# Two row tiles' softmax taken by column halves, earlier, with the row sums from a column of ones, on eight Trainium2 cores

## The chip, the cores and the metric

The kernel runs on all 8 cores of one Trainium2 chip, each core on its own batch element, with no traffic between cores. The metric is the device time in microseconds (us) of the slowest core. A core has TensorE (PE; PEld is its weight load), VectorE (DVE), ScalarE (ACT), GpSimd (POOL) and SyncE (SP), which here only issues DMAs. Each engine runs its own queue in order, and engines meet at semaphores.

## The reference, cut to what matters

```python
# x (8, 1024, 256), adj (1024, 1024) of 0 and 1
h = maximum(layernorm(x), 0)
mi, mj = h @ Wi.T, h @ Wj.T
x = x + deg[:, None] * (mi + b) + adj @ mj       # deg: row sums of adj
h = maximum(layernorm(x), 0)
hh = h @ W1                                       # (1024, 128)
e = leaky_relu((hh @ a0) + (hh @ a1).T, 0.2)      # (1024, 1024), one row per node
e = e + -1e9 * (1 - adj)
x = x + concatenate([softmax(e) @ hh, hh], -1)
```

## The kernel before, in words

A core holds its 1024 rows as T = 8 row tiles of 128. Nothing schedules the work but the order in which each engine's block is written; that order and the semaphores are the whole plan.

First layer: after the first layernorm and the linear map (until about 22.7 us), `neighbours(t)` on TensorE adds up 8 source tiles j for row tile t, two matmuls for each j. VectorE takes each result: `first_layer` (multiply by the degree, add to x), `stats2` and `center2` (the second layernorm's sums, and the subtraction of the mean). For the last two row tiles (COUNTED) the degree is counted by ScalarE (`count_neighbours`), so `add_mi` does most of the addition ahead and `add_neighbours` the rest. GpSimd raises the variance to the power -0.5 (`inverse_deviation`). `attention_sums(0)` and `(1)` on VectorE form the two columns of `wa` that give the node's own and its neighbours' score (the semaphore `wa_sums`).

Second layer, by row tile: `transpose2` (TensorE), `hi2` (relu on ScalarE), `attention_rows` (TensorE; the first of them waits for `wa_sums`), `hh_copy` (ScalarE) gives `hh`, whose extra columns are the two scores. `spread_n` (TensorE) spreads the neighbours' score of the 8 tiles along the 1024 columns of `n_bc`; no full row of scores exists before the last tile's `hh`.

Attention, by row tile t, in four row buffers: `leaky` (ScalarE, leaky relu of `n_bc` plus the own score), the masked scores with their row extreme (VectorE, `score_rows`, one instruction and a read of its accumulator), `exponent` (ScalarE), `transpose_p` (8 transposes on TensorE into two PSUM banks), `copy_pT` (VectorE, for odd tiles the first half by ScalarE's `copy_pT_half`), `attend` (8 fp32 matmuls, each run as two instructions), `result` (VectorE), and the store. Tile 0 alone has its leaky relu, scores and exponential cut at column 512, with one maximum for both. Before TensorE's first `transpose_p`, `keep_warm` runs 11 matmuls without use.

Masks: the adjacency tiles are turned into 0 or -1e9 by ScalarE (tiles 0, 1), VectorE (3) and GpSimd (4, 6, 7, 5, 2), the last in turn with `inverse_deviation`.

## Time and profile before

| | |
|---|---|
| median of 3 runs | 76.78 us (76.66 to 77.13) |
| the profiled execution | 77.06 us, of which the slowest core's span is 74.9 us |
| spans of the 8 cores | 72.9 to 74.9 us |
| granted TensorE clock | 0.997 to 1.000 of full speed (mean of each core) |
| busy share of the span | PE 89%, DVE 70%, ACT 65%, POOL 42% |

The profile is of one execution, on its slowest core (core 6); times in it count from that core's first instruction. A row of the timeline is: start, duration, engine, line, operation, output <- input with shape, and in brackets the idle time of the engine ahead of it and what ended that. Neighbouring rows overlap where an engine is pipelined, so the step from one start to the next is often shorter than the duration. Matmul ends are modelled; the chain of waits gives TensorE's steps between starts instead.

### The profile page before, as it was taken

The numbers are of one execution on the slowest core, as the hardware profiler recorded it, in microseconds if no ns is written. First come the engines' busy times: TensorE is split into PE (matmuls) and PEld (weight loads), VectorE is DVE, ScalarE is ACT, GpSimd is POOL, SyncE is SP. The second block draws the span as 40 slices with busy tenths as digits, with TensorE's granted clock in tenths as the row PEclk, the third lists the DMA queues.
The fourth block names the chain that finished last, engine by engine and source line by source line (L and its number), as shares of the span: only waits on it lengthen the run. The fifth ranks groups of instructions, "written<-read, shape, count | busy, mean of one in ns | idle before, by whom it ended". The sixth has DMA issues, their size and how long they took to land.

```text
span 74.9 us, 1397 instructions; the slowest of 8 cores (72.9 to 74.9 us)
## 1 busy us (share of the span) xinstructions
PE 66.9 (89%) x465; PEld 56.1 (75%) x465; DVE 52.6 (70%) x132; ACT 48.4 (65%) x87; POOL 31.3 (42%) x55
## 2 busy tenths in 40 slices
PE   3995799798999999999999787968999999999960
PEld 1333488465889999999999664446899999999950
DVE  1009889853435699999999945699689999994410
ACT  3404517295999915999781593899999898863000
POOL 1003315999999043399993479990000000000000
DMA  0799999999999999998400000000000030210431
GB/s 0 124 361 234 282 278 280 341 269 337 339 308 332 324 321 352 332 306 256 190 22 0 4 0 0 0 0 0 0 9 0 8 132 0 93 47 0 140 114 35
DMA packets 4183, 11.56 MB, mean 154 GB/s; under 512 B 464, under 2 KB 976, under 8 KB 4176
## 3 DMA queue, kind: packets, MB, share of 16 engines
q1 hardware_dynamic: 4032, 11.41, 49.1%
q8 instruction: 4, 0.07, 0.5%
q10 hardware_dynamic: 144, 0.07, 0.3%
q14 instruction: 3, 0.02, 0.1%
HBM read 10.42 MB, written 1.05 MB: 153 GB/s over the span
## 4 chain that ended last, share of the span: by engine, by line
PE 63%; ACT 12%; DMA 6%; issue 6%; DVE 5%; POOL 4%; DVEq 0%; ACTq 0%; POOLq 0%
PE single L761 17%; PE single L670 10%; PE single L671 10%; PE pair L606 10%; DMA xs<-in_front 6%; PE pair L601 6%; POOL xn L239 4%; ACT adj_t_raw L380 3%; ACT adj_t_raw L337 3%; ACT hh L328 2%; DVE stats L403 2%; PE single L601 2%; PE single L651 2%; PE single L641 2%; ACT hT_hi L282 1%
## 5 line engine op out<-in xcount | busy, mean ns | idle before, releaser
L670 PE MATMUL single<-mj_hi,adjT 128*128 128x258 f32 (+1 forms) x64 | 16.1, 291 | 0.0
L761 PE MATMUL single<-hh,adj_t_raw 128*128 128x128 f32 x128 | 15.7, 276 | 0.1
L671 PE MATMUL single<-mj_lo,adjT 128*128 128x256 f32 x64 | 15.6, 282 | 0.0
L761 PEld LDWEIGHTS single<-hh,adj_t_raw 128*128 128x128 f32 x128 | 14.9, 192 | 0.3 <-DVE adj_t_raw L563 0.3
L542 DVE CUSTOM_DVE_ANT_0 adj_t_raw<-adj_t_raw,mask_raw 128x1024 f32<-128x1024 f32 (+1 forms) x9 | 11.0, 1226 | 2.5 <-ACT adj_t_raw L337 2.5
L670 PEld LDWEIGHTS single<-mj_hi,adjT 128*128 128x128 f32 x64 | 12.1, 189 | 0.2
L671 PEld LDWEIGHTS single<-mj_lo,adjT 128*128 128x128 f32 x64 | 12.1, 188 | 0.0
L218 POOL TENSOR_SCALAR rstd<-moments 128x1 f32<-128x1 f32 (+1 forms) x12 | 3.4, 284 | 15.4 <-DVE moments L407 15.0
L403 DVE BATCH_NORM_STATS2 stats<-xs 128x6 f32<-128x256 f32 x16 | 6.5, 422 | 4.6 <-DMA xs<-in_front 4.4
L606 PE MATMUL pair<-ident,adj_t_raw 128*128 128x128 f32 x64 | 8.7, 276 | 1.0 <-ACT adj_t_raw L377 0.5
L337 ACT ACTIVATE adj_t_raw<-n_bc,hh 128x1024 f32<-128x1024 f32 (+1 forms) x9 | 9.0, 1014 | 0.4 <-PE n_bc L693 0.4
L612 PE MATMUL single<-warm 128*128 128x512 bf16 x25 | 8.2, 490 | 1.2 <-DVE warm L400 1.2
L380 ACT ACTIVATE adj_t_raw<-adj_t_raw,neg_max 128x1024 f32<-128x1024 f32 x7 | 8.0, 1146 | 1.3 <-DVE neg_max L542 1.3
L563 DVE COPY adj_t_raw<-pair 128x512 f32<-128x512 f32 (+1 forms) x9 | 7.8, 864 | 1.3 <-PE pair L606 1.3
L606 PEld LDWEIGHTS pair<-ident,adj_t_raw 128*128 128x128 f32 x64 | 7.1, 141 | 2.1 <-ACT adj_t_raw L377 1.3
L221 POOL TENSOR_TENSOR rstd<-rstd,minus_half 128x1 f32<-128x1 f32 (+1 forms) x12 | 7.9, 658 | 1.0
L295 ACT CAST adjT<-adj_t_raw 128x1024 fp32r<-128x1024 int32 x8 | 8.2, 1047 | 0.0
L612 PEld LDWEIGHTS single<-warm 128*128 128x128 bf16 x25 | 2.9, 120 | 4.9 <-issue 2.5
L321 ACT ACTIVATE h2T<-pair 128x256 f32<-128x256 f32 x8 | 3.1, 387 | 4.9 <-PE pair L606 4.8
L255 POOL TENSOR_SCALAR mask_raw<-mask_raw 128x1024 f32<-128x1024 int32 x5 | 5.4, 1086 | 1.3 <-DMA mask_raw<-in_adj 1.3
L234 POOL TENSOR_TENSOR mi_b<-mi_b,small 128x256 f32<-128x256 f32 x8 | 5.7, 738 | 0.2 <-ACT mi_b L290 0.2
L601 PE MATMUL pair<-wa,h2T 128*128 128x130 f32 x32 | 5.0, 278 | 0.4 <-ACT h2T L321 0.4
(69 smaller groups left out, 108.1 us busy)
## 6 DMA issues: line engine op xcount, KB each, us to landing
adj_t_raw<-in_adj_t SPq DMA_DIRECT2D x8, 512.0 KB, 14.0
mask_raw<-in_adj SPq DMA_DIRECT2D x8, 512.0 KB, 20.2
out<-xs SPq DMA_DIRECT2D x3, 256.0 KB, 2.4
xs<-in_front SPq DMA_DIRECT2D x2, 256.0 KB, 5.2
wl_raw<-in_front SPq DMA_DIRECT2D x2, 256.0 KB, 4.7
xs<-in_front SPq DMA_DIRECT2D x1, 512.0 KB, 7.0
small<-in_front SPq DMA_DIRECT2D x1, 384.0 KB, 8.0
out<-xs SPq DMA_DIRECT2D x1, 128.0 KB, 2.0
```

Source lines behind the costliest of these rows:

```text
L221: pool.tensor_tensor(rstd[:, n, tiles], rstd[:, n, tiles], minus_half[:, 0:tiles.stop - tiles.start], ALU.pow).then_inc(rstd_ready[n], 1)
L295: act.copy(adjT[:, t, :], adj_t_raw[:, t, :]).then_inc(adjT_ready, 1)
L337: act.activation(row[t % ROW_BUFFERS][:, cols], n_bc[:, cols], ACT.Prelu, bias=hh[:, t, S_COL:S_COL + 1], alpha=SLOPE).then_inc(leaky_read ...
L380: act.activation(scores, scores, ACT.Exp, bias=neg_max[:, t:t + 1], scale=-1.0, accum_out=den[:, t:t + 1]).then_inc(p_ready, 1)
L403: dve.bn_stats(stats[:, n, t, :], xs[:, t, :]).then_inc(bn_done[n], 1)
L542: return dve.tensor_tensor_reduce(buffer, buffer, mask[t][:, cols], -1.0, FAR, ALU.add, ALU.min, lowest)
L601: ins = nc.tensor.matmul(bank, w, m, start=first and n == 0, stop=n == len(pairs) - 1)
L606: ins = nc.tensor.transpose(bank[:, P * q:P * q + P], tile, ident[:])
L612: nc.tensor.matmul(bank, warm[:, 0:P], warm[:], start=True, stop=True)
L670: nc.tensor.matmul(bank[:, 0:width], w, mj_hi[:, j, 0:width], start=j == 0, stop=False)
L671: ins = nc.tensor.matmul(bank[:, 0:D], w, mj_lo[:, j, :], start=False, stop=j == T - 1)
L761: ins = nc.tensor.matmul(o_bank[t % O_BANKS][:, 0:H], pT[t % 2][:, j, :], hh[:, j, 0:H], start=j == 0, stop=j == T - 1)
```

## The change

1. The softmax of row tiles 0 and 1 (SPLIT = 2) is done by column halves. The first half has its own maximum (`neg_max_part`), exponential, transposes and `attend`; the second half's scores start from the first half's maximum, so that their accumulator is the joint one. A weight exp(first maximum - joint maximum) per row (`weigh_first_half`, ScalarE) scales the first half's product (VectorE), and `join` adds the second half's.
2. The leaky relu of tiles 0 to 3 is done in halves; the four first halves need the spread of tiles 0 to 3 only, and stand earlier in ScalarE's order. The first-half scores of tiles 0 and 1 stand in VectorE's order ahead of the last two `add_neighbours`.
3. The row sums come from TensorE: `hh` has two columns of ones behind its values, `attend` takes 129 columns, and the accumulator of the exponential is gone. For tiles 2 and up the reciprocal (`weigh`), which waits for `attend`, stands ahead of the next scores; before, it stood behind them.
4. GpSimd's masks stand ahead of `inverse_deviation` and wait for the first layer's result of the tile (`x1_ready`), so they begin when VectorE begins that tile's sums.
5. TensorE's order: `transpose2`, the first four `spread_n` and `attention_rows` are put between the matmuls of `neighbours`, and `attention_rows` one tile earlier. `keep_warm` is 5 matmuls instead of 11. ScalarE counts one neighbour tile ahead of the first `hi2`; `add_mi` follows tiles 3 and 4.

```diff
-POOL_MASKS = {1: 4, 2: 6, 3: 7, 4: 5, 7: 2}
+POOL_MASKS = {2: 4, 3: 6, 4: 7, 5: 5, 6: 2}
...
             for t in range(T):
+                if t in POOL_MASKS:
+                    pool.wait_ge(x1_ready, t + 1)
+                    pool.sem_inc(pool_passed)
+                    make_mask(POOL_MASKS[t])
                 pool.wait_ge(moments_ready[1], t + 1)
                 pool.sem_inc(pool_passed)
                 inverse_deviation(1, slice(t, t + 1), t + 1)
-                if t in POOL_MASKS:
-                    make_mask(POOL_MASKS[t])
...
+            def weigh_first_half(t):
+
+                act.activation(part_weight[:, t:t + 1], neg_max_part[:, t:t + 1], ACT.Exp, bias=neg_max[:, t:t + 1],
+                               scale=-1.0).then_inc(weight_ready, 1)
...
+            for t in range(SPLIT, T):
                 exponent(t)
-                if t - 1 in ACT_HALVES:
+                if t == SPLIT:
+                    part_copy(1, 1)
+                if t > SPLIT and t - 1 in ACT_HALVES:
                     copy_pT_half(t - 1)
                 if t < T - 2:
                     leaky(t + 2)
...
+                    dve.wait_ge(scores_ready, part_count(t, 0))
+                    score_rows(t, halves[1], neg_max[:, t:t + 1], neg_max_part[:, t:t + 1]).then_inc(scores_ready, 1)
+                else:
+                    score_rows(t, halves[0], neg_max_part[:, t:t + 1]).then_inc(scores_ready, 1)
...
+            part_copy(0, 0)
+            part_copy(1, 0)
+            part_scores(0, 1)
+            part_scores(1, 1)
+            weigh_first_half(0)
+            part_copy(0, 1)
             scores(2)
-            copy_pT(1)
+            weigh_first_half(1)
             for t in range(3, T):
-                scores(t)
-                result(t - 3)
+                if t - 3 < SPLIT:
+                    join(t - 3)
+                    scores(t)
+                    part_result(t - 3)
+                else:
+                    weigh(t - 3)
+                    scores(t)
+                    result(t - 3)
                 copy_pT(t - 1)
...
             for t in range(T):
-                neighbours(t)
+                neighbours(t, range(2))
                 if t >= 2:
                     transpose2(t - 2)
-                if t >= 3:
-                    attention_rows(t - 3)
+                if t == T - 2:
+                    for n in range(T // 2):
+                        spread_n(n)
+                neighbours(t, range(2, 6))
+                if t >= 2:
+                    attention_rows(t - 2)
+                neighbours(t, range(6, T))
...
-            keep_warm(single[0][:], 11)
-            transpose_p(0)
-            attend(0, 0)
-            transpose_p(1)
-            attend(0, 1)
-            for t in range(2, T):
-                transpose_p(t)
-                attend(t - 1, 0)
-                attend(t - 1, 1)
+            attend(1, 0)
+            keep_warm(p_bank[0][:, 0:512], 5)
+            transpose_p(0, 1)
+            transpose_p(1, 1)
+            attend(0, 1)
+            attend(1, 1)
+            transpose_p(2, 0)
+            transpose_p(2, 1)
+            for t in range(3, T):
+                for half in range(2):
+                    transpose_p(t, half)
+                for half in range(2):
+                    attend(t - 1, half)
```

How the order changes is shown at three places. A row gives the line, the operation, output <- input and, in brackets, the semaphores that it waits for. TensorE before, where the first `attention_rows` stands (L601, behind all of `neighbours(3)`; L670 and L671 are its last pair of matmuls, L606 is `transpose2(1)`):

```order
L670 MATMUL single<-mj_hi,adjT 128x258
L671 MATMUL single<-mj_lo,adjT 128x256
L606 MATMUL pair<-ident,xn 128x128 [waits xn2_ready]
L606 MATMUL pair<-ident,xn 128x128
L601 MATMUL pair<-wa,h2T 128x130 [waits wa_sums,h2_ready]
L601 MATMUL pair<-wa,h2T 128x130
L670 MATMUL single<-mj_hi,adjT 128x258 [waits adjT_ready,agg_read]
```

TensorE now, at the same instruction (L716); L786 and L787 are the matmuls of `neighbours(2)`:

```order
L786 MATMUL single<-mj_hi,adjT 128x258
L787 MATMUL single<-mj_lo,adjT 128x256
L716 MATMUL pair<-wa,h2T 128x130 [waits wa_sums,h2_ready]
L716 MATMUL pair<-wa,h2T 128x130
L786 MATMUL single<-mj_hi,adjT 128x258
L787 MATMUL single<-mj_lo,adjT 128x256
```

The wait for `wa_sums` has moved from behind `neighbours(3)` to between the sixth and the seventh source tile of `neighbours(2)`.

VectorE before, from row tile 6's first layer to the first scores (L542; L504 is `add_neighbours`):

```order
L504 TENSOR_TENSOR xs<-single,xs 128x256 [waits agg_done,mi_x_ready]
L403 BN_STATS stats<-xs 128x6 [waits x1_ready]
L407 BN_AGGR moments<-stats 128x2 [waits bn2_done]
L429 TENSOR_SCALAR xn<-xs,moments 128x256 [waits moments2_ready]
L504 TENSOR_TENSOR xs<-single,xs 128x256 [waits agg_done,mi_x_ready]
L403 BN_STATS stats<-xs 128x6 [waits x1_ready]
L407 BN_AGGR moments<-stats 128x2 [waits bn2_done]
L429 TENSOR_SCALAR xn<-xs,moments 128x256 [waits moments2_ready]
L542 ISA adj_t_raw,neg_max_part<-adj_t_raw,mask_raw 128x512 [waits leaky_ready,mask_act]
```

VectorE now, the same stretch (L596 are the scores, L573 `add_neighbours`):

```order
L596 ISA adj_t_raw,neg_max_part<-adj_t_raw,mask_raw 128x512 [waits leaky_ready,mask_act]
L596 ISA neg_max_part 128x1
L573 TENSOR_TENSOR xs<-single,xs 128x256 [waits agg_done,mi_x_ready]
L472 BN_STATS stats<-xs 128x6 [waits x1_ready]
L476 BN_AGGR moments<-stats 128x2 [waits bn2_done]
L498 TENSOR_SCALAR xn<-xs,moments 128x256 [waits moments2_ready]
L596 ISA adj_t_raw,neg_max_part<-adj_t_raw,mask_raw 128x512 [waits leaky_ready,mask_act]
L596 ISA neg_max_part 128x1
L573 TENSOR_TENSOR xs<-single,xs 128x256 [waits agg_done,mi_x_ready]
L472 BN_STATS stats<-xs 128x6 [waits x1_ready]
L476 BN_AGGR moments<-stats 128x2 [waits bn2_done]
L498 TENSOR_SCALAR xn<-xs,moments 128x256 [waits moments2_ready]
```

Two half-row scores, each with a wait for ScalarE's leaky relu, now stand in front of the last two tiles' layernorm.

ScalarE before, from tile 0's exponentials (L377) to its share of tile 1's copies (L387; L337 are leaky relus, L380 exponentials of whole rows):

```order
L337 ACTIVATE adj_t_raw<-n_bc,hh 128x1024 [waits hh_ready,n_spread]
L377 ACTIVATE adj_t_raw,den_half<-adj_t_raw,neg_max 128x512 [waits scores_ready]
L377 ACTIVATE adj_t_raw,den_half<-adj_t_raw,neg_max 128x512
L337 ACTIVATE adj_t_raw<-n_bc,hh 128x1024 [waits hh_ready,n_spread]
L380 ACTIVATE adj_t_raw,den<-adj_t_raw,neg_max 128x1024 [waits scores_ready]
L337 ACTIVATE adj_t_raw<-n_bc,hh 128x1024 [waits hh_ready,n_spread]
L380 ACTIVATE adj_t_raw,den<-adj_t_raw,neg_max 128x1024 [waits scores_ready]
L387 COPY adj_t_raw<-pair 128x512 [waits pt_done]
```

ScalarE now, where tile 0's second-half exponential (L388 with `neg_max`), the two weights (L392) and tile 2's exponential (L449) stand:

```order
L388 ACTIVATE adj_t_raw<-adj_t_raw,neg_max 128x512 [waits scores_ready]
L392 ACTIVATE part_weight<-neg_max_part,neg_max 128x1
L381 ACTIVATE adj_t_raw<-n_bc,hh 128x512 [waits hh_ready,n_spread]
L388 ACTIVATE adj_t_raw<-adj_t_raw,neg_max 128x512 [waits scores_ready]
L392 ACTIVATE part_weight<-neg_max_part,neg_max 128x1
L381 ACTIVATE adj_t_raw<-n_bc,hh 128x512 [waits hh_ready,n_spread]
L449 ACTIVATE adj_t_raw<-adj_t_raw,neg_max 128x1024 [waits scores_ready]
L409 COPY adj_t_raw<-pair 128x512 [waits pt_done]
```

ScalarE's share of tile 1's copies, L409, which `attend(1, 1)` waits for, stands behind tile 2's whole exponential, as L387 did; but on TensorE `attend(1, 1)` now stands ahead of `transpose_p(2, 0)`, as the diff shows, where before tile 2's transposes stood ahead of tile 1's `attend`.

## Rows read from the trace of the kernel before

**Rows 1.** The page: busy time, share of the span and instructions of each engine.

```profile
PE 66.9 (89%) x465; PEld 56.1 (75%) x465; DVE 52.6 (70%) x132; ACT 48.4 (65%) x87; POOL 31.3 (42%) x55
```

**Rows 2.** Busy us by stretch: length, PE, PEld, DVE, ACT, POOL, granted clock, DMA, GB/s.

```profile
22.70:41.00 18.30, 18.30 (x155) 18.04 (x154) 16.25 (x45) 13.59 (x24) 11.14 (x19) 1.00 0.75 246
41.00:46.50 5.50, 4.15 (x32) 3.46 (x32) 3.85 (x10) 3.10 (x8) 4.03 (x8) 1.00 0.00 1
46.50:50.00 3.50, 2.95 (x16) 1.31 (x14) 2.42 (x4) 3.06 (x6) 3.50 (x7) 1.00 0.00 0
```

**Rows 3.** The chain of waits, 28.4 to 31.5 us: start, step, what.

```profile
28.49 0.12 PE single L671
28.61 0.22 PE pair L606 x2
...
30.96 0.45 PE pair L601 x4
```

**Rows 4.** The timeline, VectorE at 29.86 us.

```profile
29.86 0.08 DVE L475 DVE_READ_ACCUMULATOR2_ANT wa<- 128x1 f32 x1
29.86 0.48 DVE L485 SCALAR_TENSOR_TENSOR agg<-mi_b,single 128x256 f32<-128x256 f32 x1
```

**Rows 5.** The first adjacency DMA of the masks: issue, and time to landing.

```profile
L195 SPq DMA_DIRECT2D mask_raw<-in_adj x1: 612/612/612, 9.0 to 9.0; - x1
DMA to landing us min/median/max: 18.5/18.5/18.5
```

**Rows 6.** The timeline: a mask on GpSimd, and two of VectorE's centres.

```profile
33.71 1.05 POOL L255 TENSOR_SCALAR mask_raw<-mask_raw 128x1024 f32<-128x1024 int32 x1
33.77 1.15 DVE L429 TENSOR_SCALAR xn<-xs,moments 128x256 f32<-128x256 f32 x1
...
40.58 0.35 DVE L429 TENSOR_SCALAR xn<-xs,moments 128x256 f32<-128x256 f32 x1
```

**Rows 7.** The timeline, VectorE, the last row tile of the first layer.

```profile
42.24 0.42 DVE L504 TENSOR_TENSOR xs<-single,xs 128x256 f32<-128x256 f32 x1
...
43.37 0.35 DVE L429 TENSOR_SCALAR xn<-xs,moments 128x256 f32<-128x256 f32 x1
```

**Rows 8.** The timeline: from the first leaky relu to the first transposes.

```profile
43.74 0.69 ACT L337 ACTIVATE adj_t_raw<-n_bc,hh 128x512 f32<-128x512 f32 x1
...
46.61 1.69 ACT L337 ACTIVATE adj_t_raw<-n_bc,hh 128x512 f32<-128x512 f32 x2 [0.41 <-PE n_bc L693]
47.51 0.88 DVE L542 CUSTOM_DVE_ANT_0 adj_t_raw<-adj_t_raw,mask_raw 128x512 f32<-128x512 f32 x1 [1.53 <-ACT adj_t_raw L337]
...
48.63 0.72 ACT L377 ACTIVATE adj_t_raw<-adj_t_raw,neg_max 128x512 f32<-128x512 f32 x1 [0.33 <-DVE neg_max L582]
...
49.50 0.66 PE L606 MATMUL pair<-ident,adj_t_raw 128*128 128x128 f32 x4 [0.55 <-ACT adj_t_raw L377]
```

**Rows 9.** The chain of waits, the last 18 us: start, step, what.

```profile
54.47 1.09 PE pair L606 x8
55.56 1.79 PE single L761 x16
...
60.01 0.87 PE pair L606 x8
...
72.57 0.35 DVE xs L576
```

**Rows 10.** The timeline: one round of copy, scores and exponential.

```profile
56.01 1.22 DVE L563 COPY adj_t_raw<-pair 128x1024 f32<-128x1024 f32 x1
...
57.14 1.22 DVE L542 CUSTOM_DVE_ANT_0 adj_t_raw<-adj_t_raw,mask_raw 128x1024 f32<-128x1024 f32 x1
...
58.40 1.15 ACT L380 ACTIVATE adj_t_raw<-adj_t_raw,neg_max 128x1024 f32<-128x1024 f32 x1 [0.36 <-DVE neg_max L542]
```

**Rows 11.** Groups by shape: matmuls of two widths, xcount | busy us, mean ns.

```profile
L670 PE MATMUL single<-mj_hi,adjT 128*128 128x258 f32 x48 | 12.0, 291 | 0.0
...
L670 PE MATMUL single<-mj_hi,adjT 128*128 128x256 f32 x16 | 4.1, 292 | 0.0
```

More of the change, by code:

```diff
@@ L20 @@
 ROW_BUFFERS = 4
+SPLIT = 2
 COUNTED = 2
@@ L358, in _ @@
+            adj_columns(2)
+            adj_columns(3)
+            adj_columns(4)
+            count_neighbours(T - 2)
+            for t in range(2, T):
+                hi2(t - 2)
+                if t == T - 1:
+                    part_exponent(0, 0)
+                if t + 3 < T:
+                    adj_columns(t + 3)
+                hh_copy(t - 2)
                 if t == 2:
-                    for late in range(COUNTED_FROM, T):
-                        count_neighbours(late)
+                    count_neighbours(T - 1)
@@ L717, in _, with transpose_p @@
             linear_rest(7)
+            def transpose_p(t, half):
+                if t < SPLIT:
+                    pe.wait_ge(p_ready, part_count(t, half))
+                    if half == 0:
+                        pe.wait_ge(x1_ready, T - SPLIT + t + 1)
+                    elif t == 0:
+                        pe.wait_ge(h2_ready, T)
+                    else:
+                        pe.wait_ge(hh_ready, T)
+                elif half == 0:
+                    pe.wait_ge(p_ready, tile_count(t))
+                    wait_copied(t - 2, 1)
+                    if t - 2 >= SPLIT:
+                        wait_copied(t - 2, 0)
+                bank = half_bank(t, half) if t < SPLIT else p_bank[t % 2][:, N // 2 * half:N // 2 * half + N // 2]
+                transposes(bank, [row[t % ROW_BUFFERS][:, P * j:P * j + P] for j in range(
+                    T // 2 * half, T // 2 * half + T // 2)]).then_inc(pt_done, 1)
@@ new lines, in wait_copied, with attend @@
+            def wait_copied(t, half):
+                if copied_by_act(t, half):
+                    pe.wait_ge(pT_act, copies_by_act(t))
+                else:
+                    pe.wait_ge(pT_dve, copies_by_dve(t, half))
+            def attend(t, half, js=range(T // 2)):
+                if js[0] == 0:
+                    wait_copied(t, half)
+                    if t >= O_BANKS and half == 0:
+                        pe.wait_ge(out_ready, t - O_BANKS + 1)
+                    if t == 0 and half:
+                        pe.wait_ge(hh_ready, T)
+                cols = slice(2 * H * half, 2 * H * half + H + 1) if t < SPLIT else slice(0, H + 1)
+                if t == 0 and half == 0 and js[0] == 0:
+                    pe.wait_ge(hh_ones_ready, 1)
+                if t < SPLIT and half:
+                    pe.wait_ge(weighed, t + 1)
+                for q in js:
+                    j = T // 2 * half + q
+                    first = q == 0 if t < SPLIT else j == 0
+                    last = q == T // 2 - 1 if t < SPLIT else j == T - 1
+                    ins = nc.tensor.matmul(o_bank[t % O_BANKS][:, cols], pT[t % 2][:, j, :], hh[:, j, VALUES_ONE], start=first,
+                                           stop=last)
+                if half and last:
+                    ins.then_inc(att_done, 1)
+                elif t < SPLIT and last:
+                    ins.then_inc(first_half_done, 1)
```

262 lines of the change are left out of this document (143 added, 119 removed).

## The prediction

> **What bounds the kernel now.** I read the page first, then the busy time by stage, then the chain of waits and the timeline at each seam between stages. TensorE is busy for 66.9 of 74.9 us [rows 1], and its work is of two kinds. In `neighbours` (22.7 to 41.0 us) it is busy throughout, with VectorE busy for 16.25 of the 18.3 us [rows 2]: two engines close to their limit. From 54.5 us the chain is TensorE alone, 0.87 us of transposes and 1.79 us of `attend` for each tile, with no gap until the last result starts at 72.57 [rows 9]. Between them (41.0 to 50.0 us) lies the seam: TensorE is busy 4.15 of 5.50 and 2.95 of 3.50 us, the latter largely with `keep_warm` [rows 2], while the last layernorm, hh, the spread, the leaky relu, the scores and the exponential follow one another. From the second half's leaky relu (46.61) to the first transposes (49.50) it is 2.9 us [rows 8]. This seam is what the change fills; what it puts in front of it and behind it decides.
>
> I time the changed kernel, on core 6: start from the trace, and at each instruction take the later of its engine's last step and its inputs.
>
> **TensorE until the last `neighbours`.** Steps are 0.12 us a matmul, 0.22 for `transpose2`, 0.45 for `attention_rows` [rows 3]. Before, `neighbours(2)` ended at 28.61 [rows 3] and `neighbours(7)` at about 41.0, where the fully busy stretch ends [rows 2]. Now the first `attention_rows` stands 12 matmuls into `neighbours(2)`: 28.61 less four matmuls (0.48) plus one `transpose2` (0.22) is 28.35. It needs `wa_sums`, and VectorE ends `attention_sums(1)` at 29.94 [rows 4]; nothing ahead of that is changed on VectorE. So TensorE waits from 28.35 to 30.0: **1.65 us lost**, which the old place (30.96, rows 3) hid behind `neighbours(3)`. This I take whole; the other end is 0, if VectorE's sums came earlier, for which I see no cause. ScalarE doesn't add to it: the counted tile lands at 9.02 + 18.5 = 27.5 [rows 5], its count takes about a microsecond, and the first `hi2` is out by 29.0.
>
> From 30.0 TensorE has to issue 0.45 + 0.48 (end of tile 2, 30.95), then 2.59 for each of tiles 3, 4 and 5 (16 x 0.12 + 0.22 + 0.45) = 38.7, and in tile 6 up to its `attention_rows` 12 x 0.12 + 0.22 + 0.45 for the four moved spreads + 0.45 = 2.56: 41.3. The end of `neighbours(7)` is then 0.48 + 2.59 later, 44.35, so +3.3 us: 1.65 of wait, the rest work that before stood behind the matmuls (a `transpose2`, two `attention_rows`, the spreads).
>
> **VectorE in the same stretch.** Before it started tile 2 at 29.86, late against TensorE, which had it ready at 28.8 [rows 3, 4]. Now that result is ready only at 31.1, and VectorE has idled 1.2 us. Its four or five microsecond-sized steps per tile then fit within TensorE's 2.59, but for tile 3 (its own mask, an `add_mi`). The masks "at the sums" cost here: a centre beside a mask took 1.15 us against 0.35 alone, and ended 0.16 us after the mask did [rows 6]; the sums ahead of it take 0.65 of the mask's 1.05 us, so each masked tile pays about 0.4. Bounds are 0 and 0.8 (the row's own loss); the old place paid the 0.8 at tile 3 alone, so over the stage I take this term as even, and I book nothing but the last mask (below). Tile 5's centre ends at about 41.7, against 40.9.
>
> The Trainium skill, "SBUF — State Buffer", section "SBUF: two separate sides", says that the port pair which VectorE and GpSimd share is an exclusive lock for a whole instruction, so that the loser blocks fully. By it the centre would run its 0.35 after the mask's end, 34.76 + 0.35 = 35.1; the trace has 34.92. It speaks against masks that begin right ahead of a centre: by the rule as it stands the sum below would be 0.2 us more, by the row it is as given.
>
> **The early halves.** ScalarE's first leaky relu waits for the tile 4 `hh`: 41.3 + 0.2 (matmul's end) + 0.37 (`hh_copy`) is 41.85, and 0.69 later [rows 8] it is 42.5. In VectorE's order the half scores stand ahead of `add_neighbours(6)`, whose sum has been ready since about 42.0. So VectorE waits from 41.7 to 42.7 (ScalarE to VectorE took 0.2, rows 8). A half score is priced between half a full one, 0.65 (1.22 in rows 10), and the 0.88 of rows 8, beside GpSimd; I take 0.65, as GpSimd rests there. Then the last two tiles: from 42.24 to 43.72 one took 1.5 us [rows 7]. The sum: 42.7 + 0.65 + 1.4 + 0.4 (mask 2 now lies on this centre) + 0.65 + 1.4 = **47.2** for the last centre, against 43.72: +3.4.
>
> From there to the second half's leaky relu it took 2.9 us before (46.61, rows 8); now the same chain of transposes, relu, rows, hh and spread runs, with tile 1's half transposes and two matmul pairs of `attend` in gaps that the relus leave: I take 2.7, so 49.9 against 46.61, **+3.3 us**. TensorE uses this time for 0.87 of half transposes and 1.8 of half `attend`s, 2.7 us of work that before came later.
>
> **The ramp.** From the leaky relu at 49.9: 0.7 + 0.2, score 0.88 (GpSimd adds hh beside it, as in rows 8), exponential 0.72: tile 0's second transposes at 52.4. The same steps took 2.9 us before, with the extra reduction. VectorE then copies them (52.4 + 0.7, until 53.8) ahead of tile 2's scores, 53.8 to 55.0; exponential 55.0 to 56.1; and only then ScalarE's copy for tile 1, 0.57 long (56.6), which `attend(1, 1)` waits for. Tile 2's transposes stand behind that: 56.65 + 0.9 = **57.55**, where before they were at 54.47 [rows 9] with tile 1's `attend` (1.79) still to come as cover. TensorE idles about 0.9 us for tile 1's second exponential and 1.5 for this copy.
>
> Tile 2 out of PSUM: 58.5 + 1.2 (rows 10) = 59.75; `join` and its reciprocal, 0.45 (a 128-column result of VectorE is bounded by 0.16 and 0.42; I take 0.25, plus the wait on it); scores 60.2 to 61.4, exponential to 62.55 [rows 10]. TensorE's tile 4 transposes start at 62.6, against 60.01 [rows 9]: **+2.6 us**. In between it has had tile 3's 0.87 and tile 2's 1.8, so it idles 1.5 us.
>
> **The steady part.** From tile 4 on TensorE's 0.87 + 1.79 per tile stand as before. The column of ones: widths of 258 and 256 took 291 and 292 ns [rows 11], so the least is nothing; by columns 129/128 of 1.79 us is 0.014 a tile, under 0.1 for all; I take 0.05. The reciprocal ahead of the scores makes these wait for `attend` three tiles back: 0.13 + 0.1 + 1.22 + 1.15 + gaps of 0.1 = 2.7 us until the transposes, against the 2.66 that TensorE has to do meanwhile. It comes out even; 0 to 0.3 us, of which I take 0. The missing accumulator reads are in these steps. So +2.6 + 0.05 = **+2.65 us** at the last result. The two stores behind it are as before.
>
> Against the profiled execution that is 77.06 + 2.65 = 79.7; against the median, which lies 0.3 us lower, 76.78 + 2.65 = 79.4 us. **Forecast: 79.4 us, slower by 3.5%.**
>
> **The rivals.** *The ramp closes up (faster).* TensorE's work from tile 0's second transposes at 52.4 is 0.87 + 1.79 + 6 x 2.67 = 18.7 us, so without idling it ends at 71.1, and the time is 76.78 - 1.35 = 75.4. It needs tile 2's exponential and the copy of tile 1 out by 55.2, when `attend(0, 1)` ends, against 56.6 by my steps, so it decides by 1.4 us of ScalarE's and VectorE's queues; for it speaks that 8 to 10 short steps are each estimated, against it that every one of them is in order on two engines. Chance 0.15. *Half of it (no change):* tile 1's copy costs 0.5 instead of 1.5, and the echo at tile 4 is gone: 79.4 - 2.4 = 77.0. Chance 0.14. *The sums at the first `attention_rows` wait less, or VectorE regains them (mildly slower):* 79.4 - 1.0 to 1.6, 78.1. Chance 0.15; rows 4 speak against the former. *The clock falls.* TensorE's gaps of 1.65 us and of 0.9 and 1.5 us are new, and `keep_warm` is halved. The granted clock was 1.00 in both thinner stretches of before [rows 2], so this has 0.04; a tile at the lower level would take 5.3 instead of 2.66: 82.1. The Trainium skill, "TensorE: Matmul & The Clock Gate", section "HAM oscillation — how this bites in real kernels", says that waits between matmuls can throw the clock to half, which is this rival; no stretch of this trace shows it.
>
> *The change doesn't do what it says:* the early halves are hardly early. The first leaky relu goes from 43.74 to 41.85, while all that follows it goes 3.3 us later; this is in the forecast.
>
> **How the numbers follow.** The forecast's own band is 78.4 to 80.6 (steps of 0.1 to 0.3 in some fifteen places, the mask term, the even loop), with 0.52. The measurement here can tell a change of about 1% (0.8 us). Faster by more: 0.15; within: 0.14; slower: 0.52 + 0.15 + 0.04 = 0.71. The range goes from 76.1, which leaves out most of the faster rival, to 80.8.
>
> **What would show it.** A TensorE wait of 1.6 us at the first `attention_rows`; VectorE waiting about 1 us for the first leaky relu; the last centre at 47 us; `n_bc` complete at 49.9; a wait of 1.5 us before tile 1's second `attend`, behind ScalarE's copy; tile 4's transposes at 62.6. Wrong it is if TensorE runs without gaps from 52 us, or if the wait for `wa_sums` isn't there.

## The result, and the profile after

The changed kernel takes **82.34 us** (median of 4 runs, 81.46 to 82.72); the kernel before, in the runs beside it, 76.95. The ratio is 1.068, interval [1.054, 1.081]: 5.2 us slower, against 2.65 us forecast. It leaves out the slowest execution of each kernel (82.72 and 83.19), over 1.5% above the fastest of theirs; the others take 82.05 and 76.86 on average. The direction held, and every wait that was named is there; the forecast had half of the size.

Two traces have different starts. Where runs are compared below, all times stand on the clock of the trace after, core 0: both are laid together at ScalarE's first cast of adjacency columns after 21 us (23.52 before, 23.06 after), ahead of which nothing was moved. Rows of before read 0.46 lower on it: the last result stood at 72.11 and now stands at 76.70, **4.59 us later**. That leaves 0.6 us of the 5.2, and the list of cores (span, mean granted clock) has one that is slower than the rest (78.7 to 79.8 us):

```profile
core 0: 79.1 us, clock 1.000
...
core 5: 80.8 us, clock 0.979
```

The one execution of the four in which no core stands out (81.46 us, slowest core 79.6) is 4.6 us over the average of before. In the one of 82.64 us core 4 is at a clock of 0.979 (span 80.7 us). In the one of 82.04 the slowest core is 0.8 us over the next at a clock of 0.997 (80.2 us), so the clock isn't all of it.

The 72.11 is core 6's, the slowest of before and the one that the prediction was worked out on. On the common clock cores 0 and 6 of that trace end at 72.1 to 72.3, the other six at 71.1 to 71.2; after the change seven cores end at 76.7. Before, cores 6 and 1, timeline:

```profile
31.61 1.17 POOL L255 TENSOR_SCALAR mask_raw<-mask_raw 128x1024 f32<-128x1024 int32 x1 [1.25 <-DMA mask_raw<-in_adj]
...
33.77 1.15 DVE L429 TENSOR_SCALAR xn<-xs,moments 128x256 f32<-128x256 f32 x1
```

```profile
30.16 1.12 POOL L255 TENSOR_SCALAR mask_raw<-mask_raw 128x1024 f32<-128x1024 int32 x1 [0.24 <-DMA mask_raw<-in_adj]
...
33.00 0.36 DVE L429 TENSOR_SCALAR xn<-xs,moments 128x256 f32<-128x256 f32 x1
```

On cores 0 and 6 GpSimd's masks stand later, because it had waited 1.25 to 1.53 us for its first rows (0.19 to 0.53 on the others), and one of them meets tile 3's addition to x and centre on VectorE.

The front, core 0, timeline (start, length, engine, what; in brackets idle time before it and what ended it), answering to [rows 3, 4]:

```profile
27.77 1.06 ACT L404 ACTIVATE adj_t_raw<-mask_raw 128x1024 f32<-128x1024 int32 x1 [1.77 <-DMA mask_raw<-in_adj]
...
28.83 0.36 ACT L363 ACTIVATE h2T<-pair 128x256 f32<-128x256 f32 x1
...
29.40 0.08 DVE L544 DVE_READ_ACCUMULATOR2_ANT wa<- 128x1 f32 x1
...
29.63 0.69 PE L716 MATMUL pair<-wa,h2T 128*128 128x130 f32 x4 [1.67 <-DVE wa L544]
...
30.97 0.48 DVE L554 SCALAR_TENSOR_TENSOR agg<-mi_b,single 128x256 f32<-128x256 f32 x1 [1.49 <-PE single L787]
```

The wait of 1.67 us is the one forecast. But `hi2(0)` ended only at 29.19, 0.29 before the sums, since ScalarE had stood 1.77 us in front of it waiting for the rows to count: two causes end almost together, and the prediction had seen one.

The same view from the early halves to the last centre, answering to [rows 6 to 8]:

```profile
38.16 1.05 POOL L295 TENSOR_SCALAR mask_raw<-mask_raw 128x1024 f32<-128x1024 int32 x1 [0.76 <-DVE xs L557]
...
38.56 0.80 DVE L498 TENSOR_SCALAR xn<-xs,moments 128x256 f32<-128x256 f32 x1
...
39.41 0.44 PE L721 MATMUL pair<-ident,xn 128*128 128x128 f32 x2 [0.45 <-DVE xn L498]
...
42.05 1.26 ACT L381 ACTIVATE adj_t_raw<-n_bc,hh 128x512 f32<-128x512 f32 x2
...
42.95 0.69 DVE L596 CUSTOM_DVE_ANT_0 adj_t_raw<-adj_t_raw,mask_raw 128x512 f32<-128x512 f32 x1 [0.94 <-ACT adj_t_raw L381]
...
47.03 0.35 DVE L498 TENSOR_SCALAR xn<-xs,moments 128x256 f32<-128x256 f32 x1
...
50.27 1.27 ACT L381 ACTIVATE adj_t_raw<-n_bc,hh 128x512 f32<-128x512 f32 x2 [0.41 <-PE n_bc L810]
```

VectorE waits 0.94 us for the first leaky relu. TensorE waits 0.45 us for the centre of tile 4 inside the sums of tile 6, where the prediction had it issue without a gap. VectorE reaches that centre without a wait since tile 3 (0.23 us there), and the centres of tiles 3 and 4 took 0.81 and 0.80 us beside a mask, against 0.35 alone.

The ramp and the loop, answering to [rows 9, 10]:

```profile
56.36 0.57 ACT L409 COPY adj_t_raw<-pair 128x512 f32<-128x512 f32 x1
56.98 1.16 PE L878 MATMUL single<-hh,adj_t_raw 128*128 128x129 f32 x8 [1.31 <-ACT adj_t_raw L409]
...
63.30 1.09 PE L721 MATMUL pair<-ident,adj_t_raw 128*128 128x128 f32 x8 [0.79 <-ACT adj_t_raw L449]
...
66.34 0.17 DVE L631 RECIPROCAL rden<-single 128x1 f32<-128x1 f32 x1 [0.53 <-PE single L878]
66.55 1.23 DVE L596 CUSTOM_DVE_ANT_0 adj_t_raw<-adj_t_raw,mask_raw 128x1024 f32<-128x1024 f32 x1
...
69.02 1.09 PE L721 MATMUL pair<-ident,adj_t_raw 128*128 128x128 f32 x8 [0.17 <-ACT adj_t_raw L449]
```

`attend(1, 1)` waits 1.31 us for ScalarE's copy. Then the reciprocal waits 0.53 us for an `attend`, the scores stand behind it, and TensorE waits 0.17 us for the exponential of those scores: a ring through three engines, longer than TensorE's own work.

Core 5, timeline, the same place, and its busy us by stretch (length, PE, PEld, DVE, ACT, POOL, granted clock, DMA, GB/s):

```profile
28.31 1.06 ACT L404 ACTIVATE adj_t_raw<-mask_raw 128x1024 f32<-128x1024 int32 x1 [2.54 <-DMA mask_raw<-in_adj]
...
29.78 1.24 PE L716 MATMUL pair<-wa,h2T 128*128 128x130 f32 x4 [2.05 <-ACT h2T L363]
```

```profile
28.00:30.00 2.00, 0.22 (x1) 0.22 (x2) 1.18 (x7) 1.69 (x4) 0.94 (x2) 0.95 0.98 305
30.00:32.00 2.00, 2.00 (x10) 2.00 (x11) 0.00 (x0) 1.55 (x3) 0.00 (x0) 0.50 1.01 328
32.00:34.00 2.00, 2.00 (x14) 2.00 (x14) 1.80 (x5) 1.33 (x4) 0.80 (x1) 0.69 1.03 338
```

Its rows landed later, TensorE stood for 2.05 us, and the granted clock fell to 0.50, the lower level (1.2 GHz). Its span is 1.0 us longer than the next slowest, and the slowest core is the metric.

### The profile page after: what moved, and what is told of

Same layout as the page of the kernel before. It is cut to its first block, busy times and chain, and to the rows that moved or that the text cites. A ratio compares the mean times of both kernels' runs of the same rounds, so it can differ in the third digit from the quotient of the medians.

```text
span 80.8 us, 1406 instructions; the slowest of 8 cores (78.7 to 80.8 us)
## 1 busy us (share of the span) xinstructions
PE 68.1 (84%) x459; PEld 57.4 (71%) x459; DVE 53.2 (66%) x136; ACT 49.1 (61%) x84; POOL 29.6 (37%) x56
## 3 DMA queue, kind: packets, MB, share of 16 engines
HBM read 10.42 MB, written 1.05 MB: 142 GB/s over the span
## 4 chain that ended last, share of the span: by engine, by line
PE 30%; DMA 24%; issue 12%; DVE 11%; SPq 10%; ACT 9%; DVEq 0%; ACTq 0%
DMA mask_raw<-in_adj 24%; PE single L878 11%; PE pair L721 7%; SPq L232 7%; PE pair L716 4%; ACT adj_t_raw L449 3%; PE single L786 3%; ACT adj_t_raw L381 3%; PE single L787 3%; DVE adj_t_raw L596 3%; DVE stats L472 2%; SPq L223 2%; ACT adj_t_raw L404 1%; PE n_bc L810 1%; DVE xn L498 1%
## 5 line engine op out<-in xcount | busy, mean ns | idle before, releaser
L786 PE MATMUL single<-mj_hi,adjT 128*128 128x258 f32 (+1 forms) x64 | 17.9, 312 | 0.0
L878 PE MATMUL single<-hh,adj_t_raw 128*128 128x129 f32 x128 | 16.0, 277 | 1.6 <-ACT adj_t_raw L409 1.3
L787 PE MATMUL single<-mj_lo,adjT 128*128 128x256 f32 x64 | 16.5, 290 | 0.0
L786 PEld LDWEIGHTS single<-mj_hi,adjT 128*128 128x128 f32 x64 | 12.8, 200 | 0.1
L787 PEld LDWEIGHTS single<-mj_lo,adjT 128*128 128x128 f32 x64 | 12.8, 200 | 0.0
L381 ACT ACTIVATE adj_t_raw<-n_bc,hh 128x512 f32<-128x512 f32 (+1 forms) x12 | 9.7, 824 | 0.4 <-PE n_bc L810 0.4
L449 ACT ACTIVATE adj_t_raw<-adj_t_raw,neg_max 128x1024 f32<-128x1024 f32 x6 | 6.9, 1147 | 4.7 <-DVE neg_max L596 4.7
L596 DVE CUSTOM_DVE_ANT_0 adj_t_raw<-adj_t_raw,mask_raw 128x1024 f32<-128x1024 f32 (+1 forms) x8 | 8.7, 1086 | 1.1 <-ACT adj_t_raw L381 0.9
L721 PEld LDWEIGHTS pair<-ident,adj_t_raw 128*128 128x128 f32 x56 | 6.1, 141 | 3.1 <-ACT adj_t_raw L449 1.6
L716 PE MATMUL pair<-wa,h2T 128*128 128x130 f32 x32 | 5.8, 308 | 2.8 <-ACT h2T L363 2.8
L337 ACT CAST adjT<-adj_t_raw 128x1024 fp32r<-128x1024 int32 x8 | 8.1, 1045 | 0.0
L716 PEld LDWEIGHTS pair<-wa,h2T 128*128 128x128 f32 x32 | 4.6, 207 | 3.6 <-ACT h2T L363 3.5
L626 DVE COPY adj_t_raw<-pair 128x1024 f32<-128x1024 f32 (+1 forms) x6 | 5.7, 954 | 1.9 <-PE pair L721 1.9
L727 PE MATMUL single<-warm 128*128 128x512 bf16 x14 | 5.7, 577 | 1.2 <-DVE warm L469 1.2
L554 DVE SCALAR_TENSOR_TENSOR agg<-mi_b,single 128x256 f32<-128x256 f32 x6 | 2.9, 480 | 4.4 <-PE single L787 4.4
```

The source lines that it names most:

```text
L337: act.copy(adjT[:, t, :], adj_t_raw[:, t, :]).then_inc(adjT_ready, 1)
L381: act.activation(row[t % ROW_BUFFERS][:, cols], n_bc[:, cols], ACT.Prelu, bias=hh[:, t, S_COL:S_COL + 1], alpha=SLOPE).then_inc(leaky_read ...
L449: act.activation(scores, scores, ACT.Exp, bias=neg_max[:, t:t + 1], scale=-1.0).then_inc(p_ready, 1)
L596: return dve.tensor_tensor_reduce(buffer, buffer, mask[t][:, cols], -1.0, so_far, ALU.add, ALU.min, lowest)
L716: ins = nc.tensor.matmul(bank, w, m, start=first and n == 0, stop=n == len(pairs) - 1)
L721: ins = nc.tensor.transpose(bank[:, P * q:P * q + P], tile, ident[:])
```

## The experiments

All runs in one table. "Last result" is VectorE's last step on the common clock, on a core whose granted clock is 1.00 throughout; the fences show each trace's own clock, at most 0.61 us from it. In most runs the cores at 1.00 lie within 0.6 us of each other; they don't before, with the sums early and with the three together. The changed kernel's median holds executions with a core that fell behind, so it stands half a microsecond or more too far from the other medians; the last result is the fairer measure.

| kernel | us (median) | before beside it | ratio, interval | last result |
|---|---|---|---|---|
| before | | | | 72.11 |
| changed | 82.34 | 76.95 | 1.068 [1.054, 1.081] | 76.70 |
| sums early | 80.42 | 76.51 | 1.051 [1.044, 1.059] | 76.20 |
| attend behind | 80.06 | 76.51 | 1.046 [1.041, 1.052] | 75.48 |
| weigh behind | 80.35 | 76.51 | 1.049 [1.043, 1.056] | 75.77 |
| masks as before | 81.32 | 76.51 | 1.063 [1.057, 1.068] | 76.74 |
| halves behind | 81.71 | 76.56 | 1.064 [1.058, 1.071] | 76.72 |
| sums early, high part first | 79.70 | 76.56 | 1.040 [1.037, 1.044] | 75.20 |
| three together | 78.49 | 76.56 | 1.023 [1.018, 1.027] | 73.84 |
| all five | 77.82 | 76.56 | 1.015 [1.012, 1.019] | 73.26 |
| all five, whole sums | 77.01 | 77.26 | 0.994 [0.991, 0.998] | 72.26 |
| before, masks moved alone | 77.19 | 77.26 | 1.000 [0.997, 1.004] | 72.36 |
| whole sums, relus early | 74.74 | 76.63 | 0.976 [0.972, 0.980] | 70.18 |

**Sums early.**

```diff
-                if t < K:
-                    attention_sums(t)
+                if t == 0:
+                    for k in range(K):
+                        attention_sums(k)
```

> The changed kernel with both attention_sums behind VectorE's first row tile, nothing else. Theory (the waits add up): TensorE's wait of 1.67 us at the first attention_rows goes to under 0.2, n_bc is complete 1.3 to 1.7 us earlier, and no core has a stretch at half clock, so the time falls by 1.5 to 2.5 us from about 82.0, to 79.5 to 80.5. Rival (VectorE's order sets the front anyway): the wait is regained where VectorE takes the masked tiles and waits for the first leaky relu, and the time falls by less than 0.6.

TensorE's first attention rows on core 1:

```profile
28.45 0.71 PE L717 MATMUL pair<-wa,h2T 128*128 128x130 f32 x4 [1.09 <-ACT h2T L363]
```

1.09 of the 1.67 us stay here, now for ScalarE's `h2T`, and 0.50 us are gained. It depends on the core: the wait that stays is 0.28 to 1.57 us over the eight cores, by how late the rows to be counted land, and the last result comes 0.06 to 1.37 us earlier. The medians give 1.25 us (1.068 less 1.051), and no core in this profile falls to the lower clock for long (means from 0.996). The sums were one of two causes.

**Attend behind.**

```diff
-            attend(1, 1)
             transpose_p(2, 0)
             transpose_p(2, 1)
+            attend(1, 1)
```

> The changed kernel with tile 2's transposes ahead of tile 1's second attend on TensorE, as tile 2's stood before. Theory: TensorE's 1.3 to 1.5 us wait for ScalarE's copy is covered by 0.9 us of transposes, and VectorE's copy of tile 2 starts about 1.4 us earlier, so tile 4's scores do; the time falls by 0.9 to 1.4 us, to about 80.8. Rival (the exponentials of tiles 2 and 3 set the pace): it falls by less than 0.4.

The last result comes 1.22 us earlier: nearly all of the 1.31 us stall, as expected. The loop then shows the next limit; tile by tile, on core 0:

```profile
58.78 1.09 PE L721 MATMUL pair<-ident,adj_t_raw 128*128 128x128 f32 x8 [0.54 <-ACT adj_t_raw L449]
...
61.65 1.09 PE L721 MATMUL pair<-ident,adj_t_raw 128*128 128x128 f32 x8
61.80 0.17 DVE L631 RECIPROCAL rden<-single 128x1 f32<-128x1 f32 x1 [0.53 <-PE single L878]
```

The transposes are 2.87 us apart, against 2.66 in the loop before (57.19, 59.85 there), with VectorE waiting 0.53 us at a reciprocal.

**Weigh behind** (`join` and `part_result` likewise).

```diff
-                    weigh(t - 3)
                     scores(t)
+                    weigh(t - 3)
                     result(t - 3)
```

> The changed kernel with the reciprocal and the join behind the next tile's scores on VectorE, as the reciprocal stood before. Theory: VectorE's waits for attend (0.5, 0.35 us and the ones at the joins) no longer stand ahead of the scores, TensorE's gaps at tiles 4 and 6 (0.8 and 0.2 us) shrink, and the time falls by 0.4 to 0.9 us. Rival (scores are released by something else, the wait moves): change under 0.3.

0.93 us, the upper end: 0.53 by the transposes of tile 4 and 0.40 behind them. The transposes on core 2 are 2.67 and 2.66 us apart again:

```profile
65.41 1.04 PE L720 MATMUL pair<-ident,adj_t_raw 128*128 128x128 f32 x8
...
68.08 1.04 PE L720 MATMUL pair<-ident,adj_t_raw 128*128 128x128 f32 x8
...
70.74 1.04 PE L720 MATMUL pair<-ident,adj_t_raw 128*128 128x128 f32 x8
```

**Masks as before** (the old table, each mask behind the inverse deviation, without the wait for the sum).

> The changed kernel with GpSimd's masks in their old places, behind the inverse deviation and without the wait for the first layer's result. Theory (the masks at the sums only move the clash with VectorE): within 0.5 us of the changed kernel, 81.5 to 82.5; a centre or an addition to x beside a mask still takes 0.7 to 1.3 us. Rival (each mask at the sums delays a centre that TensorE waits for, 0.4 us each at tiles 3, 4 and 6): the time falls by 0.7 to 1.2 us.

Even: the last result is 0.04 us later. The centres take 0.35 us again (the five from 32.61 to 44.75), but the additions to x of tiles 3, 4 and 5 now take 0.91, 0.88 and 1.28 us instead of 0.42, as the expectation had it (core 2):

```profile
40.21 1.28 DVE L555 TENSOR_TENSOR xs<-agg,xs 128x256 f32<-128x256 f32 x1
```

TensorE waits 0.50 us for the centre of tile 4 here, against 0.45. So the two places of the masks cost the same, as the prediction booked it; what the masks cost in either place isn't shown, for no run is without them.

**Halves behind.**

```diff
-            part_scores(0, 0)
-            add_neighbours(T - 2)
-            stats2(T - 2)
-            center2(T - 2)
-            part_scores(1, 0)
-            add_neighbours(T - 1)
-            stats2(T - 1)
-            center2(T - 1)
+            for t in range(T - 2, T):
+                add_neighbours(t)
+                stats2(t)
+                center2(t)
+            part_scores(0, 0)
+            part_scores(1, 0)
```

> The changed kernel with the first-half scores of tiles 0 and 1 behind the last two tiles' neighbour sums on VectorE (their exponents and transposes moved back with them on ScalarE and TensorE), nothing else. Theory: in the changed kernel VectorE takes 5.70 us from the centre of tile 5 to that of tile 7 (41.33 to 47.03) against 2.79 before (40.12 to 42.91), because the wait for the first leaky relu (0.94 us) and two half scores with their hand-overs stand in front of the sums. Behind them the last centre comes near 44.1, the second-half leaky relus near 47.3 instead of 50.27, and the time falls by 2.5 to 3.1 us against the changed kernel, to about 78.9 where before is 76.5. Rival: the half scores then stand on the path behind the sums and the gain is given back at the seam: less than 1.2 us.

My theory fell: nothing is gained. Of the 2.9 us expected at the last centre only 0.88 came, because now VectorE waits for TensorE's sums (core 0):

```profile
42.47 0.42 DVE L572 TENSOR_TENSOR xs<-single,xs 128x256 f32<-128x256 f32 x1 [0.34 <-PE single L784]
...
45.13 0.42 DVE L572 TENSOR_TENSOR xs<-single,xs 128x256 f32<-128x256 f32 x1 [0.85 <-PE single L784]
```

For the most part the half scores had filled a wait that was there anyway. The 0.88 us were given back at the seam, as the rival had it: the second half's leaky relus come 1.11 us earlier, but tile 0's second transposes stand behind TensorE's half `attend`s and `keep_warm`, and the scores of tile 2 begin where they did (54.07 against 54.05). In this run core 7 fell to the lower clock, at the other new gap (busy us by 1 us stretch, columns as above):

```profile
56.00:57.00 1.00, 0.00 (x0) 0.00 (x0) 0.97 (x2) 1.00 (x3) 0.00 (x0) 1.00 0.00 0
57.00:58.00 1.00, 0.93 (x6) 0.93 (x7) 0.59 (x3) 1.00 (x3) 0.00 (x0) 0.78 0.00 0
58.00:59.00 1.00, 1.00 (x7) 1.00 (x7) 0.00 (x0) 1.00 (x3) 0.00 (x0) 0.50 0.00 0
```

TensorE had waited 1.63 us there for ScalarE's copy; the other seven cores, after 1.63 to 1.64 us at the same place, stayed at 1.00.

**Sums early and the high part first.** Beside the sums, on ScalarE:

```diff
             adj_columns(4)
-            count_neighbours(T - 2)
             for t in range(2, T):
...
-                if t == 2:
-                    count_neighbours(T - 1)
+                if t < 2 + COUNTED:
+                    count_neighbours(COUNTED_FROM + t - 2)
```

> The changed kernel with both attention sums behind the first centre (as in the run with the sums early) and, on ScalarE, the high part of tile 0 ahead of the first neighbour count, the two counts one tile later each. Theory: of the 1.67 us that TensorE waits at the first attention rows the sums alone account for 0.5 (the run with them early showed the next waiter, the high part of tile 0 behind a count that waits for its adjacency rows, with 1.09 us left); with both gone the second read of the aggregate comes at 29.4 to 29.7 instead of 30.97, and the last result 1.1 to 1.6 us earlier. Rival (the term as the prediction had it): the sums are the whole wait, and this run ends where the run with the sums early did, within 0.3 us.

As the theory had it: the second read of the aggregate comes at 29.39 instead of 30.97, as before the change (29.40), and the last result 1.50 us earlier. The 1.67 us had two owners, and only without both of them is it gained on every core (last results of 75.17 to 75.64).

**Three together** (sums early, attend behind, weigh behind).

> The changed kernel with the sums early, the last half of the attention of tile 1 behind the transposes of tile 2, and the inverse weights behind the scores in VectorE's loop, all three. Alone they brought the last result 0.50, 1.22 and 0.93 us earlier in their traces. Theory: three separate losses, so the sum, 2.65 us, and a little more (the loop of the run with the attention behind had a period of 2.87 us a tile, bound by VectorE's wait for the sums by the column of ones; it falls to 2.67): last result at 73.4 to 74.1, 77.0 to 77.9 us where before is 76.5. Rival: the second and third repair the same seam, so 1.7 us in all and about 79.5.

The last result at 73.84 (core 0): the three add up there, 2.86 us; on the other cores at 1.00 it lies between 73.17 and 74.43, with a wait for the counted rows of 0.56 to 1.86 us. The median is 0.6 us over the range expected, and the three executions without a fallen clock, 78.11 to 78.56, are over it too. In the profile core 7 has TensorE waiting 1.95 us for `h2T`, a granted clock of 0.50 from 30 to 32 us and a span of 78.5 against 75.7 to 76.7 on the others. The count that waits for its rows still stood ahead of the high part here.

**All five** (the three, the high part first, the halves behind).

> The changed kernel with all five orders put right: the three together, the high part of tile 0 first, and the half scores behind the last neighbour sums. What is left of the change is the softmax by halves with its early half relus, the sums by a column of ones and the masks begun at the sums. Theory (all the loss is order, the work itself costs nothing on the path): last result near 70 to 71.7, faster than before (its last result at 72.1) by 0.5 to 2 us. Rival (the added half scores, hand-overs and masks beside the centres cost on the path wherever they stand): slower than before by 0.5 us or more.

The rival's number was right: still 1.5% slower. The last centre is at 44.69, against 42.91 before, and VectorE waits for the last two sums as with the halves behind (0.34 and 0.85 us). What is left in front of it is TensorE's order, tried next, and the masks: four centres take 0.68 to 0.87 us instead of 0.35.

**All five, whole sums.** TensorE has its old order in the sums (on ScalarE the copies of hh then come one tile later, and the early relus at the last tile):

```diff
             for t in range(T):
-                neighbours(t, range(2))
+                neighbours(t, range(T))
                 if t >= 2:
                     transpose2(t - 2)
...
-                neighbours(t, range(2, 6))
-                if t >= 2:
-                    attention_rows(t - 2)
-                neighbours(t, range(6, T))
+                if t >= 3:
+                    attention_rows(t - 3)
```

> The kernel with all five orders put right, and on TensorE also the order of the kernel before: a row tile's neighbour sums whole, then the transposes two tiles back and the attention rows three tiles back (ScalarE's copies of them one tile later, the early half relus at the last tile). Theory: with the half scores out of the way, the last centre still came 1.8 us later than before (44.69 against 42.91 from the same start) because the transposes and attention rows of two tiles back stand inside the neighbour sums, and TensorE waits in them for VectorE's centre and ScalarE's high part while VectorE waits for the sums. Whole sums bring the last centre to 43.0 to 43.8, the second-half leaky relus to 46.2 to 46.9 (48.1 with the five), and the last result to 71.0 to 72.0, against 73.26 with the five and 72.11 before: 75.3 to 76.5 us. Rival: the late last centre is the masks beside the centres and the half relus on ScalarE, and this run is within 0.4 us of the five.

The last centre comes at 43.47 and the second-half relus at 46.70, both as expected, and VectorE no longer waits for the sums. So the small pieces set inside the sums, with ScalarE's order that goes with them, cost 1.2 us at the last centre. From 27.70 to the last centre VectorE now shows no wait, and in that stretch its five centres beside a mask take 0.69 to 1.05 us instead of 0.35, 2.5 us together. The last result, 72.26, is 0.26 us outside the range. The seam now holds on ScalarE and VectorE (core 0):

```profile
54.29 1.09 PE L718 MATMUL pair<-ident,adj_t_raw 128*128 128x128 f32 x8 [1.16 <-ACT adj_t_raw L448]
```

**Before, masks moved alone.**

> The kernel before with the changed start of GpSimd's masks alone (at the sum of a tile, other tiles). Theory (the prediction's, and the changed kernel with the old masks, which ended 0.04 us later in its trace): even, within 0.3 us of before. Rival one: the seam of the kernel before gains, since its last mask stretches the first half score to 1.33 us, against 0.69 without: faster by 0.4 to 0.9 us. Rival two: a centre beside the mask takes 0.68 to 0.81 instead of 0.35 us at five tiles and the sum falls on the path: slower by 0.7 us or more.

Even in the time. The second half score shrank from 0.88 [rows 8] to 0.69 us, and it gave nothing. By core, in the one trace of each, it isn't even: all eight last results lie at 71.8 to 72.4 now, where six of before lay at 71.1 to 71.2. On those six it is rival two that fits; cores 0 and 6 of before had their masks on the path already, and the slowest core is the time. Over all executions the mean span of a core is 0.25 us longer (74.69 against 74.44).

**Whole sums, relus early.** The edits on TensorE's last sums and on VectorE; besides, TensorE takes tile 0's second transposes ahead of `attend(1, 0)` with two `keep_warm` instead of five, and ScalarE has the early relus of tiles 0 and 1 ahead of the high part of tile 5, those of 2 and 3 one and two high parts or copies later:

```diff
+                if t == T - 1:
+                    neighbours(t, range(4))
+                    for n in range(T // 2):
+                        spread_n(n)
+                    neighbours(t, range(4, T))
...
             part_copy(0, 0)
-            part_copy(1, 0)
             part_scores(0, 1)
+            part_copy(1, 0)
             part_scores(1, 1)
             weigh_first_half(0)
-            part_copy(0, 1)
             scores(2)
+            part_copy(0, 1)
```

> The kernel with whole sums, and its seam put in another order: the first half of the row of neighbour terms is spread after four of the eight column blocks of the last tile's sums, so that four half relus lie in ScalarE's idle time there (1.86 us before the high part of tile 5), and VectorE takes the second half scores of tiles 0 and 1 and the scores of tile 2 ahead of the copies that nobody waits for yet. Theory: ScalarE is the bound of the seam (in the run with whole sums it idled 0.41 and 0.51 us between 46.7 and 54), so 1.25 us of relus taken out of it bring the transposes of tile 2 from 54.07 to 52.3 to 53.0, those of tile 3 from 56.60 to 54.6 to 55.4, and the last result from 72.26 to 70.2 to 71.2: 1.2 to 2.3 us faster than before. Rival: the seam is a chain of hand-overs (relu, score, exponent, transposes, copy), not one engine's work, and gains under 0.5 us on the run with whole sums, which was 0.4 us faster than before.

**74.74 us, 2.4% faster than before** (1.9 us), and the fastest kernel here. Tile 3's transposes and the last result (70.18) came at or just ahead of the early end of what was expected, but with three engines' orders changed at once the run doesn't show which change did it. Core 3, the relus in ScalarE's idle time, and the transposes of tile 3 (54.47 on the common clock, 56.60 with whole sums alone):

```profile
40.38 1.27 ACT L381 ACTIVATE adj_t_raw<-n_bc,hh 128x512 f32<-128x512 f32 x2 [0.95 <-PE n_bc L808]
...
54.75 1.09 PE L719 MATMUL pair<-ident,adj_t_raw 128*128 128x128 f32 x8 [0.18 <-ACT adj_t_raw L449]
```

## Why the prediction was wrong

The mechanism was right and the sum was short by 1.9 us in the trace, and by about 0.6 us more in the time, which goes by the slowest of eight cores (a fallen clock in two of the four executions, a core late without one in a third). On the clock of before (after plus 0.46), step by step:

| step | forecast | measured |
|---|---|---|
| TensorE's wait at the first `attention_rows` | 1.65 us | 1.67 us |
| first leaky relu | 41.85 | 42.51 |
| end of the last centre | 47.2 | 47.84 |
| second half's leaky relu | 49.9 | 50.73 |
| tile 0's second transposes | 52.4 | 53.20 |
| tile 2's transposes | 57.55 | 58.43 |
| tile 4's transposes | 62.6 | 63.76 |
| last result | 75.2 | 77.16 |

- **"ScalarE doesn't add to it"**, with the first `hi2` out by 29.0, failed. The sum took the landing of the counted tile from core 6 of before (27.5); here the count began at 28.23 and `hi2` was out at 29.65 (29.19 plus 0.46), and on cores 3 and 5 it was the one waited for. The size of the wait came out right because the sums ended as late.
- **"steps per tile then fit within TensorE's 2.59"** (VectorE's, tile 3 excepted) failed, and most of the 0.66 us at the first leaky relu is that. With the transposes only four matmuls into the sums of a tile, TensorE waits there for VectorE's centre (0.45 us at tile 4), and VectorE then for the sums behind. Whole sums took 1.2 us off the last centre.
- **The masks, "I take this term as even"**, with nothing booked but the last, are behind part of that. Ahead of the centre that TensorE waits for, tiles 3 and 4 paid 0.46 and 0.45 us. Even was right for core 6 and the slowest core, but by more than one row: the old place cost core 6 not 0.8 at tile 3 alone but 0.33 more there and 0.87 at tile 5's addition (38.24), and on six of the eight cores nothing at tile 3. Whether the 0.45 us wait goes without masks was not tried.
- The half scores in front of the last sums, booked with their wait as part of +3.4 us, cost nothing at the end: moved behind, the sums were late instead, and the rest was lost at the seam. The end of the last centre was forecast 0.64 us early, all of it inherited from the relu. From there to the second relu I took 2.7 us where the same step before took 2.9; it took 2.89.
- The stall at `attend(1, 1)`, forecast 1.5, was 1.31, and undoing it gave 1.22. From tile 2's transposes to tile 4's it took 0.28 more than booked: VectorE's copy of tile 2 began 1.22 us after its transposes, where the sum had 0.95.
- **"It comes out even; 0 to 0.3 us, of which I take 0"** is the term that was most mis-sized: it lies in the step from tile 4's transposes to the last result, forecast at 12.6 us, measured at 13.40. The reciprocal ahead of the scores costs 0.40 of it. (Putting it and the join behind gave 0.93; the other 0.53 lies ahead of tile 4, where the sum had the join at 0.45.) From the transposes of tile 4 to the last result it took 12.72 us before (59.85 in its timeline to 72.57; the sum counted from the 60.01 of [rows 9], 0.16 too little), 13.00 with the reciprocal behind, 13.40 after. The 0.28 left is 0.06 for the column of ones (three tiles in 8.04 instead of 7.98 us; I had taken 0.05) and 0.22 for the last reciprocal, which now follows the last `attend` and which I hadn't booked.
- **The clock rival at 0.04** was priced as one event for the kernel; that its 82.1 lies near the 82.34 is luck, since an execution without a fallen clock took 81.46. The metric is the slowest of eight cores, and with the new gaps one of them fell in three of the profiles: core 5 here, core 7 with the halves behind, core 7 with the three together. The Trainium skill, "TensorE: Matmul & The Clock Gate", section "HAM oscillation — how this bites in real kernels", says that waits between matmuls can throw the clock to half; core 5 agrees (0.50 after a wait of 2.05 us), while seven cores with 1.66 to 1.67 us stayed at 1.00.

What stays open. Whole sums measured 0.4 us faster than before though its last result is 0.15 us later on the cores compared, and 1.1 us later than on six of the cores of before. Part of it is on record: the slowest spans differ by 0.1 us, and the time less the slowest span is 1.91 us on average against 2.14 before. Every kernel by halves has 1.81 to 1.91 there, so some 0.3 us of what the fastest one gained lie outside the spans; why, no run shows. Whole sums and relus early each moved instructions on several engines together, and their parts weren't run singly. Why one core falls to the lower clock and another with the same wait doesn't was not tried.

## What to carry to other kernels

An instruction moved forward on an in-order engine brings its inputs' deadlines forward too: for each one, list every producer and what that producer's engine has in front of it, a load included, for the second-latest becomes the wait once the latest is mended. A cheap step (a reciprocal of 0.17 us) that waits for another engine and stands ahead of a long one puts the other engine's delay into the loop; put it behind. And a softmax by halves is no loss in itself: with its parts placed where an engine had idled, the same work went from 6.8% slower to 2.4% faster.

## What the runs showed of the hardware

- Waits of TensorE of 1.63, 1.95 and 2.05 us were each followed by a granted clock of 0.50 for some 3 us on that core. Equal waits (1.66 to 1.67 us on seven cores of the changed kernel, 1.63 to 1.64 on seven with the halves behind) left it at 1.00. Before has it too, in 2 of the 19 executions beside whole sums (a core's mean at 0.978).
- The rows to be counted ended ScalarE's wait after 1.17 to 2.54 us, depending on the core. The core with the longest such wait was the slowest one in three profiles: 2.54 us (changed, core 5), 2.05 (sums early, core 3), 2.44 (three together, core 7).
- A centre beside a GpSimd mask ended 0.15 us after the mask (38.56 + 0.80 against 38.16 + 1.05), as in [rows 6]. An addition to x beside a mask took 0.88 to 1.28 us instead of 0.42 (masks as before, core 2).
- The device time less the slowest core's span was 2.12 to 2.14 us for the kernel before, also with its masks moved, and 1.81 to 1.91 us for every kernel with the softmax by halves.
